# Softmax denominators over every key block on TensorE instead of pair sums on GpSimd, with output biases as products, fillers in the last trip and new order tables

## The chip, the cores and the metric

One core of one Trainium2 chip runs the whole program. The time is device microseconds of one execution; the figure of a kernel is the median of its runs.

## The reference

The input x is 16 sequences of 512 rows of 128. Two layers follow each other, each `x = x + attention(LN(x)) * silu(ffn(LN(x)))`.

```
# layer 0: 16 query heads of 64, one shared key/value head, one null key ahead of the others
q = (xn @ Wq) * 64 ** -0.5;  kv = concat([null_kv, xn @ Wkv])
attn = softmax(where(causal_mask, -max, q @ kv.T));  s = (attn @ kv) @ Wout
g = silu((silu(xn @ wg.T) * (xn @ wu.T)) @ wd.T)       # dequantized int weights
# layer 1: 16 heads of 8, with biases
qkv = xn @ W_qkv + b_qkv
s = (softmax(causal(q @ k.T / sqrt(8))) @ v) @ W_proj + b_proj
s1 = xn @ Win + bin_;  h = relu(s1[..., None] * W1 + b1)
g = silu((einsum(h, W2) + b2) @ Wout + bout)
```

The softmax divides each head's output row by the sum of its exponentials over all keys that the causal mask leaves. That sum is the denominator of which this change speaks.

## The kernel before

One trip of the program handles one sequence. The work is cut into steps with names, and three tables of text (FIRST, BOTH, LAST) say in which order every engine goes through them: FIRST for the start, BOTH for the 15 trips in which layer 0 of sequence i and layer 1 of sequence i-1 are interleaved, LAST for layer 1 of the last sequence. A `+` after a name means the sequence ahead. The digits after a colon are the PSUM banks (0 to 6) that the step's output takes; bank 7 is kept for denominators and for the first layer's output. Every engine works through the same list, does its own part of each step, and waits on semaphores of the banks: TensorE fills a bank, VectorE or ScalarE drains it, then TensorE may fill it again. So the order that stands in the tables decides how much other TensorE work lies between a fill and the next use of that bank.

The steps that matter here, with the line of their TensorE products:

- `sm.0.h.u` (L986): scores of head h with queries on partitions; VectorE (L778) adds the mask and takes each row's maximum, in place in the bank. `sm.1.g.u` (L999) is the same for layer 1, four heads at once in 32-row tiles.
- `st.0.h.u` (L1021, L1022): the scores again with keys on partitions; ScalarE (L553) writes their exponentials into `probs0`; GpSimd (L444) zeroes what the mask hides. A head's exponentials lie there as four key blocks of 512, 384, 256 and 128 query columns.
- After the last part of every second head, GpSimd's `add_keys` (L457) adds key blocks 1, 2 and 3 of two heads onto the columns that they share with block 0, into `key_sum`: three additions of 768, 512 and 256 elements per partition.
- `den.g` (L1086): for a group of four heads, four products of 128 columns on block 0 and four of 384 columns on `key_sum`, each with a 32-column matrix of ones in its own column tile. It waits for `keys_added`, and gives `probs0` back to ScalarE (`probs_used`).
- `denc`: ScalarE copies the denominators from bank 7 into `den_s` (which layer 1 uses as `att_t`). `lt` (L1100): TensorE transposes them; VectorE makes reciprocals (L812 to L823); `rt` (L1107) transposes those back; ScalarE copies them (L491); `norm.p` (L1114) spreads them, VectorE multiplies (L829), `out0.p` (L1124) multiplies by Wout.
- `av0.p` (L1072), `av1.g` (L1174): exponentials times values. `av1.g` also takes four 32-column tiles over key blocks of 512, 128, 384 and 256 columns.
- `vs` (L952): values and null scores, 4 products of 128 columns. `ffo` (L1160) and `proj` (L1202): the last products of layer 1; VectorE then adds their biases in four additions each (L860, L882). `att` (L1194) transposes the attention output, ScalarE copies it (L491) into `att_t`, `proj` reads it.
- The products of `xt`, `prep1` (L910 to L912) and the others open the last trip, LAST.

Matrices in fp32 are multiplied in two instructions each; those cut into two fp32r parts (L910 to L912, L986, L1021, L1022) in one per product.

Of the kernel before, what the change touches and what calls it, by code (L numbers as in the profile page):

```python
# [33 lines left out]
P = 128  # L34
# [48 lines left out]
def steps(text):  # L83
# [10 lines left out]
    ln.0 nx.0 cut.0 xt.0:0 cut.2 kv:1 prep0.0:2 prep0.1:3 vs:4 sm.0.0.0:5 sm.0.0.1:4 sm.0.1.0:6 sm.0.0.2:3 prep0.2:5  # L94
    sm.0.1.1:4 prep0.3:0 sm.0.1.2:6 sm.0.2.0:5 sm.0.2.1:2 sm.0.3.0:6 sm.0.3.1:5 sm.0.2.2:4 sm.0.3.2:6 max.0.0
    sm.0.4.0:5 mt.0.0:1 sm.0.5.0:2 cut.1 sm.0.4.1:3 sm.0.5.1:0 null st.0.0.0:2 st.0.1.0:5 st.0.0.1:1 st.0.1.1:3
    sm.0.6.0:6 st.0.0.2:4 sm.0.6.1:0 st.0.1.2:3 sm.0.4.2:1 sm.0.7.0:4 st.0.2.0:5 sm.0.5.2:2 st.0.3.0:3 sm.0.7.1:6
    sm.0.6.2:5 sm.0.7.2:1 st.0.2.1:4 prep0.4:2 max.0.1 gate.0:0 st.0.3.1:5 st.0.2.2:3 mt.0.1:6 cut.3 av0.0.0:4
    st.0.3.2:3 prep0.5:1 av0.0.1 av0.1.0:2 sm.0.8.0:6 sm.0.8.1:5 up.0:0 av0.1.1 den.0 st.0.4.0:6 sm.0.9.0:1 st.0.5.0:5
    sm.0.9.1:2 sm.0.8.2:0 st.0.4.1:6 st.0.5.1:4 st.0.4.2:1 sm.0.10.0:3 sm.0.9.2:6 st.0.5.2:5 st.0.6.0:2 sm.0.11.0:1  # L100
    st.0.7.0:4 sm.0.10.1:0 prep0.6:2 st.0.6.1:3 st.0.7.1:5 av0.2.0:6 ln.0+ st.0.6.2:4 sm.0.10.2:0 st.0.7.2:2
    sm.0.11.1:3 prep0.7:4 sm.0.11.2:5 max.0.2 gate.1:1 av0.2.1 sm.0.12.0:3 up.1:2 mt.0.2:0 av0.3.0:5 sm.0.13.0:4
    sm.0.12.1:6 nx.0+ av0.3.1 den.1 sm.0.14.0:2 sm.0.15.0:4 sm.0.13.1:0 st.0.8.0:5 st.0.9.0:1 st.0.8.1:3 st.0.9.1:2
    st.0.8.2:4 st.0.9.2:6 st.0.10.0:5 sm.0.12.2:0 st.0.11.0:3 sm.0.13.2:4 sm.0.14.1:2 gate.2:6 sm.0.15.1:0 sm.0.14.2:4
    sm.0.15.2:3 max.0.3 st.0.10.1:5 st.0.11.1:1 st.0.10.2:2 st.0.11.2:6 up.2:1 xt.0+:2 av0.4.0:3 mt.0.3:5 down:1
    av0.4.1 av0.5.0:4 den.2 st.0.12.0:3 st.0.13.0:0 st.0.12.1:6 st.0.13.1:2 st.0.12.2:3 st.0.13.2:5 prep0.0+:1 av0.5.1
    st.0.14.0:0 st.0.15.0:6 st.0.14.1:4 st.0.15.1:2 st.0.14.2:5 st.0.15.2:6 av0.6.0:3 kv+:0 av0.6.1 av0.7.0:1
    prep0.1+:5 av0.7.1 den.3 vs+:2 sm.0.0.0+:5 denc
# [4 lines left out]
    lt:1 prep0.2:6 sm.0.1.0:0 prep0.3:4 sm.0.2.0:3 rt:2 sm.0.0.1:0 norm.0:1 norm.1:2 sm.0.0.2:4 norm.2:3 sm.0.1.1:5  # L113
    sm.0.2.1:6 out0.0 norm.3:1 norm.4:4 out0.1 sm.0.1.2:5 out0.2 sm.0.2.2:0 sm.0.3.0:3 gate.0:6 sm.0.3.1:4 out0.3
    sm.0.3.2:1 norm.5:2 max.0.0 out0.4 norm.6:5 up.0:0 mt.0.0:1 norm.7:4 out0.5 sm.0.4.0:6 out0.6 sm.0.5.0:3
    sm.0.4.1:1 sm.0.4.2:2 sm.0.5.1:0 out0.7 gate.1:6 st.0.0.0:5 st.0.1.0:1 ln.1 up.1:4 st.0.0.1:5 st.0.1.1:6
    st.0.0.2:1 st.0.1.2:3 sm.0.6.0:6 nx.1 gate.2:0 st.0.2.0:4 sm.0.5.2:5 up.2:2 sm.0.6.1:1 xt.1:6 st.0.3.0:3
    st.0.2.1:0 sm.0.7.0:5 st.0.3.1:4 prep0.4:2 sm.0.7.1:1 sm.0.6.2:3 prep1.0:04 v1:6 s1:5 sm.0.7.2:0 down:2 st.0.2.2:4
# [46 lines left out]
class Flow:  # L165
# [6 lines left out]
    def __init__(self, homes, banks, bank_filled, bank_drained):  # L172
# [4 lines left out]
        for (stp, i), home in homes.items():  # L177
# [1116 lines left out]
```

## Time and profile before

| | |
|---|---|
| runs | 2227.12, 2228.79, 2237.76 us; median 2228.79 us |
| profiled execution, its own time | 2225.92 us |
| its span, first to last instruction | 2224.2 us |
| mean granted TensorE clock | 0.986 of full speed |
| TensorE busy | 2120.0 us, 95% |
| VectorE busy | 1681.5 us, 76% |
| ScalarE busy | 1247.6 us, 56% |
| GpSimd busy | 749.7 us, 34% |

The time of the profiled execution is 1.7 us more than the span. A matmul's end in the trace is modelled, and the next one starts before it, so the price of a group is better read from its start to the start of the next one than from busy time.

### The profile page before, as it was taken

Reading aid. Unit: us, or ns where it says so; the run is one execution under the profiler, and the core shown is the slowest. Engines: PE = TensorE matmul, PEld = TensorE weight load, DVE = VectorE, ACT = ScalarE, POOL = GpSimd, SP = SyncE. Lnnn points to the kernel's source line nnn. Section 1 sums busy time; section 2 is a strip of 40 time slices with the busy share of each in tenths; the row PEclk is TensorE's granted clock in tenths of the full one; section 3 lists DMA queues with packets and bytes.
Section 4 is the critical chain, followed back from the end, with each engine's and each line's share of the span. In section 5 each row is a group of like instructions: output and inputs, shape, how many; then the busy total and the mean of one; then the engine's idle time right before and its main releaser. Section 6 shows DMA issues by size and latency. Waiting matters only on the chain. (4 is left out here: it accounts for less than half of the span.)

```text
span 2224.2 us, 45707 instructions
## 1 busy us (share of the span) xinstructions
PE 2120.0 (95%) x15408; PEld 1376.6 (62%) x15408; DVE 1681.5 (76%) x6000; ACT 1247.6 (56%) x2562; POOL 749.7 (34%) x1068
## 2 busy tenths in 40 slices
PE   6999999999999999999999999999999999999977
PEld 4675756657566665756656566565756657566543
DVE  7597786968868597786968868697786968868554
ACT  2556465674646656465564646646465564746634
POOL 4624333342424324333342424424333332424300
PEclk9999999999999999999999999999999999999977
DMA  5221212112121121212102121121212102121000
GB/s 171 62 46 31 70 38 63 38 31 58 38 64 40 50 49 31 69 40 64 37 24 65 39 63 38 48 51 30 67 45 64 38 20 70 38 59 38 23 2 6
DMA packets 86026, 106.51 MB, mean 48 GB/s; under 512 B 13857, under 2 KB 44193, under 8 KB 85665
## 3 DMA queue, kind: packets, MB, share of 16 engines
q1 hardware_dynamic: 84176, 101.31, 18.9%
q8 instruction: 124, 2.03, 0.4%
q10 hardware_dynamic: 1616, 2.28, 0.3%
q14 instruction: 110, 0.89, 0.1%
HBM read 13.36 MB, written 4.19 MB: 8 GB/s over the span
## 5 line engine op out<-in xcount | busy, mean ns | idle before, releaser
L778 DVE CUSTOM_DVE_ANT_0 bank<-bank,res,s_null 128x512 f32<-128x512 f32 (+3 forms) x1024 | 521.0, 552 | 64.9 <-PE bank L986 54.4
L778 DVE CUSTOM_DVE_ANT_0 bank<-bank,res 128x512 f32<-128x512 f32 (+3 forms) x1024 | 467.9, 524 | 66.3 <-PE bank L999 50.1
L444 POOL TENSOR_SCALAR_AFFINE_SELECT probs<-probs 128x256 f32<-128x256 f32 x512 | 196.2, 410 | 782.4 <-ACT probs L553 782.4
L553 ACT ACTIVATE probs<-bank 128x384 f32<-128x384 f32 (+1 forms) x768 | 375.5, 532 | 98.9 <-PE bank L1022 92.1
L565 ACT ACTIVATE probs<-bank 128x384 f32<-128x384 f32 (+1 forms) x768 | 341.0, 540 | 64.1 <-PE bank L1036 61.0
L1021 PE MATMUL bank<-q_two,k_lead 128*128 128x256 f32 (+2 forms) x1024 | 338.4, 346 | 1.5 <-DMA q_max<-max_t 0.7
L1072 PE MATMUL bank<-probs,v 128*64 128x512 f32 (+3 forms) x2048 | 328.4, 444 | 4.7 <-PE bank L1086 2.7
L986 PE MATMUL bank<-k_lead,q_two 128*128 128x256 f32 (+2 forms) x1024 | 299.0, 358 | 30.6 <-DVE rowmax L778 26.6
L1022 PE MATMUL bank<-q_max,k_rest 128*128 128x256 f32 (+2 forms) x1024 | 313.7, 324 | 0.0
L778 DVE DVE_READ_ACCUMULATOR2_ANT rowmax<- 128x1 f32 x2048 | 283.5, 138 | 0.3
L457 POOL TENSOR_TENSOR key_sum<-key_sum,probs 128x512 f32<-128x512 f32 (+1 forms) x256 | 258.4, 1009 | 20.1
L1072 PEld LDWEIGHTS bank<-probs,v 128*64 128x64 f32 x2048 | 127.1, 136 | 201.5 <-issue 175.5
L491 ACT ACTIVATE o<-bank 128x512 f32<-128x512 f32 x192 | 115.8, 603 | 232.8 <-PE bank L1072 142.4
L986 PEld LDWEIGHTS bank<-k_lead,q_two 128*128 128x128 f32 x1024 | 174.9, 189 | 106.4 <-DVE rowmax L778 42.2
L457 POOL TENSOR_TENSOR key_sum<-probs 128x768 f32<-128x768 f32 x128 | 234.6, 1832 | 14.7
L1021 PEld LDWEIGHTS bank<-q_two,k_lead 128*128 128x128 f32 x1024 | 192.6, 188 | 59.4 <-issue 37.9
L1022 PEld LDWEIGHTS bank<-q_max,k_rest 128*128 128x128 f32 x1024 | 193.4, 189 | 7.8
L1174 PE MATMUL bank<-probs,v 128*32 128x512 f32 (+3 forms) x2048 | 167.3, 446 | 2.0 <-ACT probs L565 2.0
L478 POOL TENSOR_TENSOR p_arg<-s_null,rowmax 128x8 f32<-128x8 f32 x128 | 23.8, 207 | 399.7 <-DVE rowmax L778 399.7
L527 ACT ACTIVATE cut<-bank,res 128x512 fp32r<-128x512 f32 x128 | 99.5, 778 | 104.7 <-DVE q_st L757 70.8
L1124 PE MATMUL bank<-wout,o 128*128 128x128 f32 x1024 | 145.6, 278 | 4.1 <-DVE o L829 4.1
L1124 PEld LDWEIGHTS bank<-wout,o 128*128 128x128 f32 x1024 | 134.6, 192 | 12.3 <-DVE o L829 8.0
(147 smaller groups left out, 3128.6 us busy)
## 6 DMA issues: line engine op xcount, KB each, us to landing
q_two<-q_max SPq DMA_DIRECT2D x256, 128.0 KB, 2.3
q_two<-q_rest SPq DMA_DIRECT2D x256, 128.0 KB, 2.3
q_max<-q_max SPq DMA_DIRECT2D x128, 128.0 KB, 2.3
x_t<-x_dram SPq DMA_DIRECT2D x32, 256.0 KB, 2.9
q_max<-max_t SPq DMA_DIRECT2D x256, 4.0 KB
out<-x_t SPq DMA_DIRECT2D x16, 256.0 KB, 2.3
q_st<-max_t SPq DMA_DIRECT2D x128, 8.0 KB
probs<-stg_dram SPq DMA_DIRECT2D x1, 1536.0 KB, 12.3
```

The lines of the kernel that those rows point to most:

```text
L444: last = nc.gpsimd.affine_select(pr[:, j], pr[:, j], [[0, 2], [1, P]], ALU.is_ge, 0.0, base=0, channel_multiplier=-1)
L457: nc.gpsimd.tensor_tensor(total[:, :, 384 - wide:384], (pr[:, :, P:T] if n == 0 else total[:, :, 384 - wide:384]), pr[:, :, at:at + wide], ...
L491: return nc.scalar.activation(out, in_, ACT.Copy)
L553: nc.scalar.activation(probs[0][:, h % GH, a:b], ps[:, 0:b - a], ACT.Exp, scale=float(D0) ** -0.5).then_inc(drained(stp), 1)
L565: nc.scalar.activation(probs[1][:, j, a:b], ps[:, 0:b - a], ACT.Exp, scale=float(D1) ** -0.5).then_inc(drained(name), 1)
L778: last = v.tensor_tensor_reduce(ps[:, at:at + w], ps[:, at:at + w], R("maskq")[:, T - w:T], 1.0, s_null[:, h, qb:qb + 1] if layer == 0 els ...
L986: last = mm(ps[:, at:at + w], q_two[:, slot(h), P * qb:P * qb + P], k_lead[:, 0:w], start=True, stop=True)
L1021: mm(ps[:, o], k_lead[:, ks], queries(q_two[:, slot(h)], qs), start=True, stop=False)
L1022: last = mm(ps[:, o], k_rest[:, h % 2, ks], queries(q_max[:, slot(h)], qs), start=False, stop=True)
L1072: last = mm(ps[D0 * c:D0 * c + D0, P * kb:T], v0[:, kb, :], pr, start=kb == 0, stop=kb == 2, skip_group_check=True)
L1124: last = mm(ps[:, c], o0[:, p, c], wout[:, p, :], start=p == 0 and n == 0, stop=False, skip_group_check=True)
L1174: last = mm(ps[32 * j:32 * j + 32, P * kb:T], v1[:, kb, at:at + 32], pr, start=kb == 0, stop=kb == 2, skip_group_check=True)
```

## The change

Six things change at once.

1. `add_keys` and `key_sum` are gone. `den.g` waits for the mask zeroing alone (`selected`), and takes all four key blocks: 512, 384, 256 and 128 columns, four heads each.
2. The bias of `ffo` rides in row 31 of `wo1`, against a row of ones made by `b2`; the bias of `proj` is one more product of 512 columns (fp32r, a matrix of ones against the bias cut in two parts) that opens the accumulation. VectorE's eight additions per trip are gone.
3. `vs` multiplies 80 columns instead of 128.
4. `denc` waits for the products of `proj` and the drain of `ffo`, not for the end of the earlier sequence's output.
5. The last trip has 20 `warm` steps: 78 products of 512 columns in all into bank 7, whose result nothing reads, from the moment `out0` is drained.
6. All three tables are written anew.

```
-    lt:1 prep0.2:6 sm.0.1.0:0 prep0.3:4 sm.0.2.0:3 rt:2 sm.0.0.1:0 norm.0:1 norm.1:2 sm.0.0.2:4 norm.2:3 sm.0.1.1:5
+    lt:1 gate.0:3 prep0.2:5 sm.0.1.2:4 up.0:0 rt:2 sm.0.3.0:6 gate.1:1 prep0.3:3 up.1:5 norm.0:4 norm.1:0 norm.2:2
...
-                    if u == 2:
-                        add_keys(i, h)
...
-                        act.wait_ge(out_made, count(i - 1, out_made, 1))
+                        act.wait_ge(flow.filled(i - 1, "proj"), nth(i - 1, "proj"))
+                        act.wait_ge(flow.drained(i - 1, "ffo"), after(i - 1, "ffo"))
...
-                    act.wait_ge(biased, count(i, biased, 1))
+                    act.wait_ge(filled(stp), nth(i, stp))
...
-                    for n in range(NB):
-                        last = v.tensor_tensor(ps[:, P * n:P * n + P], ps[:, P * n:P * n + P], R("bp"), ALU.add)
...
+                elif kind == "warm":
+
+                    pe.wait_ge(drained("out0"), after(i, "out0"))
+                    for _ in range(stp[1]):
+                        mm(banks[SUMS][:], wq_lead[:, 0], x_lead[0][:], start=True, stop=True)
...
-                        last = mm(ps[:, P * n:P * n + P], xf[:, P * n:P * n + P], R("vs"), start=True, stop=True)
+                        last = mm(ps[:, P * n:P * n + D0 + H], xf[:, P * n:P * n + P], R("vs")[:, 0:D0 + H], start=True, stop=True)
...
-                    pe.wait_ge(keys_added, count(i, keys_added, 3 * GH // 2 * (g + 1)))
-                    for c, src in ((slice(0, P), probs[0][:, :, 0:P]), (slice(P, T), key_sum[:, GH * (g % 2):GH * (g % 2) + GH, :])):
+                    pe.wait_ge(selected, count(i, selected, GH * (g + 1)))
+                    for kb in range(NB):
                         for j in range(GH):
-                            last = mm(ps[32 * j:32 * j + 32, c], R("onehot")[:, 32 * g:32 * g + 32], src[:, j, :], start=g == 0 and c.start == 0,
-                                      stop=g == NG - 1 and c.stop == T, skip_group_check=True)
+                            last = mm(ps[32 * j:32 * j + 32, P * kb:T], R("onehot")[:, 32 * g:32 * g + 32],
+                                      probs[0][:, j, KOFF[kb]:KOFF[kb] + kw(kb)], start=g == 0 and kb == 0,
+                                      stop=g == NG - 1 and kb == NB - 1, skip_group_check=True)
...
+                    mm(ps[:].rearrange("p (n d) -> p n d", n=NB), ones_two[:], bp_two[:].unsqueeze(1).broadcast_to([P, NB, P]),
+                       start=True, stop=False, skip_group_check=True)
```

The tables decide what stands beside what. On TensorE, this is the end of a trip before the change: the last denominators (L1086), the products of `proj` (L1202), and the transposes of `lt` (L1100).

```order
L1202 MATMUL bank<-res,den_s 128x128 x4
L1072 MATMUL bank<-probs,v 64x384 x2
L1072 MATMUL bank<-probs,v 64x256 x2
L1072 MATMUL bank<-probs,v 64x512 x2
L1072 MATMUL bank<-probs,v 64x128 x2
L1086 MATMUL bank<-probs,res 32x128 x4
L1086 MATMUL bank<-key_sum,res 32x384 x4
L1072 MATMUL bank<-probs,v 64x384 x2
L1072 MATMUL bank<-probs,v 64x256 x2
L952 MATMUL bank<-res,xf 128x128 x4
L986 MATMUL bank<-k_lead,q_two 128x512
L1100 MATMUL bank<-res,den_s 128x128 x4
```

On TensorE after the change, the same end of a trip; L1075 are the denominators, L1184 is `att`, L1191 and L1194 are `proj`, L1090 is `lt`.

```order
L1075 MATMUL bank<-probs,res 32x512 x4
L1075 MATMUL bank<-probs,res 32x384 x4
L1075 MATMUL bank<-probs,res 32x256 x4
L1075 MATMUL bank<-probs,res 32x128 x4
L1184 MATMUL bank<-res,xn 128x128 x4
L975 MATMUL bank<-k_lead,q_two 128x256
L975 MATMUL bank<-k_lead,q_two 128x384
L975 MATMUL bank<-k_lead,q_two 128x256 x2
L975 MATMUL bank<-k_lead,q_two 128x384
L1191 MATMUL bank<-bp_two,ones_two 128x512
L1194 MATMUL bank<-res,den_s 128x128 x4
L1090 MATMUL bank<-res,den_s 128x128 x4
```

`proj` and `lt` were eleven rows apart and now follow each other, with ScalarE's `denc` between them; the denominators grew from two rows to four.

On TensorE at the start of a trip before the change, from `lt` (just ahead of these rows) through `rt` (L1107) to the first `norm` (L1114).

```order
L910 MATMUL bank<-x_lead,wq_lead 128x512
L911 MATMUL bank<-x_lead,wq_rest 128x512
L912 MATMUL bank<-x_rest,wq_lead 128x512
L986 MATMUL bank<-k_lead,q_two 128x512
L910 MATMUL bank<-x_lead,wq_lead 128x512
L911 MATMUL bank<-x_lead,wq_rest 128x512
L912 MATMUL bank<-x_rest,wq_lead 128x512
L986 MATMUL bank<-k_lead,q_two 128x512
L1107 MATMUL bank<-res,rt_in 128x128 x4
L986 MATMUL bank<-k_lead,q_two 128x256
L986 MATMUL bank<-k_lead,q_two 128x384
L1114 MATMUL bank<-cut,sel 128x512 x2
```

On TensorE after the change, the same place; L1097 is `rt`, L894 to L896 are the products of `gate`, `prep0` and `up`.

```order
L894 MATMUL bank<-x_lead,wgu_lead 128x512
L895 MATMUL bank<-x_lead,wgu_rest 128x512
L896 MATMUL bank<-x_rest,wgu_lead 128x512
L894 MATMUL bank<-x_lead,wq_lead 128x512
L895 MATMUL bank<-x_lead,wq_rest 128x512
L896 MATMUL bank<-x_rest,wq_lead 128x512
L975 MATMUL bank<-k_lead,q_two 128x256
L894 MATMUL bank<-x_lead,wgu_lead 128x512
L895 MATMUL bank<-x_lead,wgu_rest 128x512
L896 MATMUL bank<-x_rest,wgu_lead 128x512
L1097 MATMUL bank<-res,rt_in 128x128 x4
L975 MATMUL bank<-k_lead,q_two 128x512
```

Before, the two score products behind `rt` went into bank 0, which the scores four steps ahead had just filled; now the one product behind `rt` goes into bank 6, and gate products stand where scores stood.

On TensorE in the last trip after the change, from the end of `out0` (L1116) into layer 1: L932 are the fillers, L918 the transposes of the normalized rows.

```order
L1116 MATMUL bank<-null_out,rt_f 128x128
L932 MATMUL bank<-x_lead,wq_lead 128x512 x18
L918 MATMUL bank<-res,xn 128x128 x4
L932 MATMUL bank<-x_lead,wq_lead 128x512 x6
L894 MATMUL bank<-x_lead,qk_lead 128x512
```

Before the change nothing stood between these three pieces of work.

## Rows read from the trace of the kernel before

**Rows 1.** The page, busy time by engine, and granted clock in 40 slices.

```profile
PE 2120.0 (95%) x15408; PEld 1376.6 (62%) x15408; DVE 1681.5 (76%) x6000; ACT 1247.6 (56%) x2562; POOL 749.7 (34%) x1068
...
PEclk9999999999999999999999999999999999999977
```

**Rows 2.** Busy time by stretch: PE, PEld, DVE, ACT, POOL, then clock.

```profile
417.00:556.00 139.00, 135.55 (x994) 87.68 (x992) 109.24 (x399) 82.53 (x170) 48.07 (x69) 1.00 0.19 46
...
2132.00:2224.00 92.00, 65.92 (x406) 35.70 (x406) 47.78 (x187) 39.63 (x78) 1.02 (x1) 0.74 0.01 4
```

**Rows 3.** One line's instructions, L941 (one step per trip, two instructions), 1000 to 1200 us.

```profile
L941 PE MATMUL bank<-xf,res x4: 592/594/595, 1034.4 to 1168.4; 128*128 128x512 f32 x4
```

**Rows 4.** Waits of PE, 900 to 1435 us: total, times, longest.

```profile
PE bank L986 <- DVE rowmax L778: 6.7, 12, 1.0
```

**Rows 5.** Timeline of PE, 1013 to 1021 us: start, duration, operation.

```profile
1013.62 1.28 PE L1174 MATMUL bank<-probs,v 128*32 128x512 f32 x16
1014.84 0.50 PE L986 MATMUL bank<-k_lead,q_two 128*128 128x256 f32 x2
...
1019.33 0.43 PE L1086 MATMUL bank<-probs,res 128*32 128x128 f32 x8
1019.58 0.83 PE L1086 MATMUL bank<-key_sum,res 128*32 128x384 f32 x8
1020.34 0.70 PE L919 MATMUL bank<-ident_b,maskk_b 128*128 128x256 bf16 x4
```

**Rows 6.** Groups by line and shape, PE, whole span: count, busy, mean, idle before.

```profile
L986 PE MATMUL bank<-k_lead,q_two 128*128 128x512 f32 x256 | 117.0, 458 | 14.8 <-DVE rowmax L778 10.8 <-issue 2.9
...
L1022 PE MATMUL bank<-q_max,k_rest 128*128 128x512 f32 x256 | 101.0, 395 | 0.0
...
L1086 PE MATMUL bank<-key_sum,res 128*32 128x384 f32 x512 | 53.1, 486 | 0.0
...
L952 PE MATMUL bank<-res,xf 128*128 128x128 f32 x128 | 19.2, 295 | 0.2 <-PE bank L1086 0.2
```

**Rows 7.** Timeline of PE at two places, 1002 and 1055 us.

```profile
1002.29 0.50 PE L986 MATMUL bank<-k_lead,q_two 128*128 128x512 f32 x1
1002.72 1.30 PE L1072 MATMUL bank<-probs,v 128*64 128x512 f32 x8
...
1055.49 0.39 PE L911 MATMUL bank<-x_lead,wgu_rest 128*128 128x512 f32 x1
1055.72 0.39 PE L912 MATMUL bank<-x_rest,wgu_lead 128*128 128x512 f32 x1
```

**Rows 8.** One line, L457: its longest form, and who waited for it.

```profile
L457 POOL TENSOR_TENSOR key_sum<-probs x128: 1807/1836/1888, 42.5 to 2104.8; 128x768 f32<-128x768 f32 x128
...
  PEld bank L1086: 3.5, 16
```

**Rows 9.** Groups by line and shape, DVE, whole span (L860 reads alike).

```profile
L882 DVE TENSOR_TENSOR bank<-bank,res 128x128 f32<-128x128 f32 x64 | 14.3, 292 | 11.4 <-PE bank L1202 11.4
```

**Rows 10.** Timeline of all engines at the last `att`, 2102 to 2104 us.

```profile
2102.31 0.63 PE L1194 MATMUL bank<-res,xn 128*128 128x128 f32 x4
...
2102.97 0.60 ACT L491 ACTIVATE den_s<-bank 128x512 f32<-128x512 f32 x1
...
2103.71 1.30 PE L1072 MATMUL bank<-probs,v 128*64 128x512 f32 x8 [0.78 <-ACT den_s L491]
```

**Rows 11.** Timeline of PE in the last trip, 2129 to 2143 us.

```profile
2134.91 1.11 PE L934 MATMUL bank<-res,xn 128*128 128x128 f32 x4 [5.39 <-DVE xn L720]
...
2138.52 0.63 PE L911 MATMUL bank<-x_lead,qk_rest 128*128 128x512 f32 x1
2138.94 0.63 PE L912 MATMUL bank<-x_rest,qk_lead 128*128 128x512 f32 x1
```

**Rows 12.** One line, L778, after 2140 us, and the same form from 1000 to 1139 us.

```profile
L778 DVE CUSTOM_DVE_ANT_0 bank<-bank,res x64: 326/517/733, 2144.9 to 2195.5; 128x512 f32<-128x512 f32 x16, 128x384 f32<-128x384 f32 x16, 128x128 f32<-128x128 f32 x16, 128x256 f32<-128x256 f32 x16
...
L778 DVE CUSTOM_DVE_ANT_0 bank<-bank,res x70: 321/567/730, 999.9 to 1139.0; 128x512 f32<-128x512 f32 x19, 128x384 f32<-128x384 f32 x18, 128x128 f32<-128x128 f32 x17, 128x256 f32<-128x256 f32 x16
```

More of the change, by code:

```diff
@@ L99 @@
[L99 to L108, printed above, removed]
+    ln.0 nx.0 cut.0 xt.0:0 cut.2 kv:1 prep0.0:2 prep0.1:3 vs:4 sm.0.0.0:5 sm.0.0.1:6 sm.0.1.0:0 sm.0.1.1:1 sm.0.0.2:2
@@ L114 @@
[L114 to L118, printed above, removed]
@@ L129 @@
-    sm.0.13.2:0 st.0.11.2:6 sm.0.15.0:2 st.1.2.2:3451 sm.0.14.1:6 mt.1.3:0 av0.5.0:2 sm.0.15.1:6 av1.2.0:4 sm.0.14.2:5
-    sm.0.15.2:0 av1.2.1 max.0.3 mt.0.3:0 st.1.3.0:5136 av0.5.1 st.1.3.1:4150 den.2 st.1.3.2:3426 ffo:1 xt.0+:0
-    st.0.12.0:3 st.0.13.0:5 av1.3.0:6 st.0.12.1:4 av1.3.1 st.0.13.1:3 st.0.12.2:4 tr.0:2 st.0.13.2:1 tr.1:6
-    st.0.14.0:0 tr.2:4 prep0.0+:5 st.0.15.0:0 st.0.14.1:4 st.0.15.1:3 tr.3:2 prep0.1+:1 st.0.14.2:5 st.0.15.2:3 att:6
-    kv+:0 av0.6.0:6 proj:3 av0.6.1 av0.7.0:1 den.3 av0.7.1 denc vs+:3 sm.0.0.0+:0
+    lt:1 gate.0:3 prep0.2:5 sm.0.1.2:4 up.0:0 rt:2 sm.0.3.0:6 gate.1:1 prep0.3:3 up.1:5 norm.0:4 norm.1:0 norm.2:2
@@ new lines @@
+    gate.2:6 norm.3:1 up.2:3 sm.0.3.1:5 out0.0 norm.4:4 sm.0.2.2:0 out0.1 sm.0.3.2:2 norm.5:6 out0.2 max.0.0
+    sm.0.4.0:1 norm.6:3 out0.3 norm.7:5 out0.4 mt.0.0:4 sm.0.5.0:0 out0.5 sm.0.4.1:2 out0.6 sm.0.5.1:6 sm.0.6.0:1
+    out0.7 ln.1 down:3 sm.0.4.2:5 st.0.0.0:4 st.0.1.0:0 nx.1 st.0.0.1:2 sm.0.6.1:6 st.0.1.1:1 sm.0.5.2:4 sm.0.6.2:3
+    st.0.0.2:0 st.0.1.2:5 st.0.2.0:2 xt.1:1 sm.0.7.0:0 st.0.3.0:6 st.0.2.1:5 sm.0.7.1:4 sm.0.7.2:2 prep0.4:3
+    st.0.3.1:6 prep1.0:15 st.0.2.2:0 max.0.1 st.0.3.2:6 s1:4 av0.0.0:2 sm.1.0.0:3106 av0.0.1 av0.1.0:5 mt.0.1:4
@@ new lines @@
+    sm.1.3.0:2316 den.2 sm.1.3.1:5023 av0.5.1 st.0.12.0:1 st.0.13.0:6 st.0.12.1:5 st.0.13.1:0 st.0.12.2:4
+    sm.1.3.2:1265 st.0.13.2:3 nx.0+ st.0.14.0:0 st.0.15.0:4 st.0.14.1:1 st.1.2.1:2360 av0.6.0:5 mt.1.3:4 st.1.2.2:1236
+    st.0.15.1:0 xt.0+:4 st.0.14.2:1 st.0.15.2:2 av1.2.0:3 av0.6.1 av1.2.1 st.1.3.0:6012 av0.7.0:4 prep0.0+:5
+    st.1.3.1:3601 av0.7.1 st.1.3.2:2356 prep0.1+:0 kv+:1 av1.3.0:4 av1.3.1 vs+:2 tr.0:3 tr.1:5 sm.0.0.0+:6 sm.0.1.0+:0
+    tr.2:1 tr.3:4 sm.0.0.1+:2 sm.0.2.0+:3 den.3 att:5 sm.0.1.1+:6 sm.0.0.2+:0 sm.0.2.1+:1 proj:4 denc
@@ L143 @@
-    sm.1.3.0:4312 av1.1.1 st.1.2.0:0543 sm.1.3.1:6120 st.1.2.1:5436 sm.1.3.2:1524 st.1.2.2:3061 mt.1.3:4 ffo:2
-    av1.2.0:4 av1.2.1 st.1.3.0:3061 st.1.3.1:5243 st.1.3.2:0615 av1.3.0:2 av1.3.1 tr.0:4 tr.1:3 tr.2:0 tr.3:6 att:1
-    proj:5
+    lt:2 rt:3 norm.0:5 norm.1:4 norm.2:6 norm.3:0 out0.0 out0.1 out0.2 norm.4:2 out0.3 norm.5:1 out0.4 norm.6:6 out0.5
+    norm.7:3 out0.6 out0.7 ln.1 nx.1 warm.18.0 xt.1:6 warm.6.1 prep1.0:13 v1:4 s1:0 warm.2.2 sm.1.0.0:5312 warm.3.3
+    ex.0:4 ex.1:5 sm.1.0.1:0346 ex.2:5 ex.3:1 warm.4.4 con.0:5 sm.1.0.2:1403 ex.4:2 ex.5:6 ex.6:2 mt.1.0:0 ex.7:4
@@ L146 @@
+    warm.2.17 tr.0:4 tr.1:1 tr.2:6 tr.3:4 warm.5.18 att:0 warm.2.19 proj:2
 """)
@@ L880, in _ @@
                     ps = bank(stp)
-                    for n in range(NB):
-                        last = v.tensor_tensor(ps[:, P * n:P * n + P], ps[:, P * n:P * n + P], R("bp"), ALU.add)
-                    last.then_inc(dve_chain[1], 1)
-                    dve.wait_ge(dve_chain[1], next(chained[1]))
                     dve.wait_ge(drained("ffo"), after(i, "ffo"))
@@ L1281 @@
                                                     spread.reshape(P, -1)], axis=1)),
-        "st2": np.ascontiguousarray(rows(L0_attn_null_kv)),
+        "st2": np.ascontiguousarray(np.concatenate([rows(L0_attn_null_kv), bp_two, np.ones((P, P), f)], axis=1)),
         "wout": a(L0_attn_Wout),
```

92 lines of the change are left out of this document (48 added, 44 removed).

## Prediction, written before the result was known

> **What bounds the kernel now.** Look first at the page's busy times: TensorE works 2120.0 us, 95% of the span, at a granted clock of nine tenths or more in every slice but the last two; VectorE, the next, has 76% [rows 1]. Then at one steady stretch: of 139 us TensorE is busy 135.55, VectorE 109.24 (79%), GpSimd 48.07 [rows 2]. A trip is about 133.6 us long: from the first of L941's two instructions in one trip to the second in the next it is 134.0 us, and the two of a step are less than their 0.6 us of duration apart [rows 3]. So TensorE stands idle 3.45 us in 139, or 3.3 us per trip, and about half of that has one releaser, VectorE's row maxima: 6.7 us in the four trips of [rows 4], 1.7 per trip. The steady part is therefore a queue of TensorE work with little air in it: what is added to that queue is paid in full, apart from what a new order takes out of the idle time and out of TensorE's own overheads. VectorE, ScalarE and GpSimd work is paid only where TensorE waits for it. The last trip is another matter: from 2132 to 2224 us TensorE is busy 65.9 of 92 us at a granted clock of 0.74 of full [rows 2], so some half of that time is spent at 1.2 GHz and half at 2.4.
>
> **Denominators: the main term.** Before, a group takes 128 + 384 = 512 columns for each of four heads; after, 512 + 384 + 256 + 128 = 1280. From its first start to the next group's start it takes 1020.34 - 1019.33 = 1.01 us now [rows 5]. The same four-tile shape with 512 + 128 = 640 columns, in `av1`, takes 1014.84 - 1013.62 = 1.22 us. That is 0.21 us for 128 columns, or 1.7 ns per column, and about 0.15 us per group that don't depend on columns. The 768 further columns cost 1.3 us. An upper bound is two `av1` halves, 2 x 1.22 = 2.44 us less 1.01, 1.43 us, which pays the fixed part twice; in the new order the four blocks stand in one run, so I take 1.32. The 512 instructions of L1086 [rows 6], eight to a group, are 64 groups: **+85 us**, between 83 and 92.
>
> **What the removed sums give back.** GpSimd loses its longest work (1.84 us for the first of three additions, [rows 8]), but TensorE waited for those sums only 3.5 us in 16 waits [rows 8], about all of it in the idle time that is counted below. I set nothing for it here. If the cover were gone, those 3.5 us are its whole price.
>
> **Biases and values.** The bias product of `proj` is one more fp32r product of 512 columns per trip, and such a product holds the queue for 1055.72 - 1055.49 = 0.23 us [rows 7]: 16 x 0.23 = **+4 us**. The bias of `ffo` costs no instruction. VectorE loses 14.3 + 14.3 us of additions in the whole span [rows 9], 1.8 us per trip. That lies behind TensorE's 95% except at the very end, where four of them (0.9 us) stand on the path to the last store. `vs` with 80 columns: its 128 instructions are busy 19.2 us [rows 6]; by columns 48/128 of that goes, 7 us, and if the weight load sets their pace nothing does. Taking **-2 us**.
>
> **The new order, twice.** First, TensorE pays when the tile shape changes. A score product of 512 columns between a 32-row and a 64-column group holds the queue for 1002.72 - 1002.29 = 0.43 us where one among its like holds it 0.23 [rows 7]: 0.1 us for each of its two edges; with what the neighbours lose at the same edges, up to 0.2. Counted over one trip of the program's own order, before has 90 such changes and after 81. Nine times 0.15 us in 15 trips: **-20 us**, between -13 and -27. Second, the waits. The scores behind `rt` no longer go into a bank that VectorE has just been given, which is a place where one of the waits of up to 1.0 us in [rows 4] can stand, and a trip that is longer for TensorE and 1.8 us shorter for VectorE leaves VectorE at some 75%. I take 2.0 of the 3.3 us of idle time per trip out. One wait is new: `lt` now stands right behind `proj`, and between them ScalarE must copy the denominators into the buffer that `proj` reads. What that pattern costs is seen at the last `att`: four short products, a 0.60 us copy, and TensorE 0.78 us idle before the next [rows 10]. Behind `lt` queue the gate products and, through VectorE's reciprocals, `rt` and the whole normalization. Net -2.0 + 0.8 = -1.2 us per trip, 15 trips: **-18 us**. Bounds: all idle time gone and nothing new, -50; nothing gone, +12.
>
> **The last trip.** At 0.74 of full clock, 65.9 us of busy time would be 65.9 x 0.74 = 49 us at full clock: 17 us is the most that fillers can give. They are 78 products at 0.23 us, 18 us, put into 26 us of idle time. The first 18 take 4.1 us where TensorE waits 5.39 us for the normalized rows [rows 11], so they fit; the product after it, which now starts 2138.94 - 2138.52 = 0.42 us behind its neighbour, would take the 0.23 of the steady part. `lt`, `rt` and `norm` get no filler, and some fillers stand ahead of work that is ready. I take two thirds, -12, and the 0.9 us of additions: **-13 us**. Bounds: -18, and +17 if the clock gains nothing and every filler delays. The Trainium skill says the same of the cause ("TensorE: Matmul & The Clock Gate", section "Why this matters for your kernels": gaps in TensorE's work bring it back to the half rate, so matmuls should stay back to back); the trace agrees as far as 0.74 in a stretch with 28% idle goes.
>
> **The sum.** Own time 2225.9 + 85 + 4 - 2 - 20 - 18 - 13 = 2261.9. The median of the runs shown, 2228.8, lies 2.9 above that execution, less than the terms are known to; I predict **2262 us**, 1.5% over the median. With all costs at their low bounds the sum is 2225.9 + 83 + 4 - 7 - 27 - 50 - 18 = 2211; with all at the high ones 2225.9 + 92 + 4 - 13 + 12 + 17 = 2338.
>
> **Rivals.**
>
> *Faster: the order takes out what the busy time hides.* Without the two order terms the sum is 2299.9. To come 0.5% (11 us, about what this measurement tells from no change) below the median, 2217.7, the order must return 82 us, 5.5 per trip. Idle time and edges hold 3.3 + 1.8 = 5.1. For it: waits shorter than a matmul's modelled tail count as busy. L986 at 512 columns is busy 117.0/256 = 0.46 us apiece, its like L1022 101.0/256 = 0.39 [rows 6], and only L986 waits for VectorE. Against it: the order would have to leave next to no wait at all, with a new one of 0.8. At 6.5 per trip it gives 2202.
>
> *No change.* The order returns 4.0 to 5.5 us per trip: 2218 to 2240, say 2230. That is nearly all idle time and all nine changes.
>
> *Much slower.* The new tables fit no better than the old: edges -13, waits +12, and the fillers cost as much as the clock gains: 2225.9 + 85 + 4 - 2 - 13 + 12 + 0 = 2312.
>
> *VectorE freed from GpSimd.* If GpSimd's two-input additions slowed VectorE's passes, their end would speed VectorE up and empty the idle time: at most -50 us instead of -18, 2230. Against it: the maxima of the last trip, when GpSimd does nothing (1.02 us of 92, [rows 2]), take at most 733 ns, those of the steady part, where it is busy a third of the time, 730 [rows 12]. The Trainium skill has this rule ("GPSIMD Engine Reference", section "Key points": GpSimd shares its SBUF interfaces with VectorE, with contention where VectorE reads two SBUF inputs). The maxima read PSUM and SBUF, and the trace shows no contention for them.
>
> **How the numbers follow.** The forecast (2240 to 2290) gets 0.55, much slower 0.11: together 0.66 for slower. No change 0.18, with the freed VectorE (0.03) in it. Faster 0.16. The range cuts a tenth at each end: below, into the faster case, 2205; above, into the much slower one, 2300. The likeliest case alone spans 2240 to 2290.
>
> **What the next profile would show.** The denominator groups start to next start about 2.3 us (right), or under 2.0 (the columns are cheaper than I think). A trip from one L941 to the next of 135.5 to 137 us; under 133.6 makes the forecast wrong, and then TensorE's idle time and the time held by L986's like must have fallen by more than 4 us per trip. An idle gap of 0.6 to 0.9 us ahead of `lt` for ScalarE in every trip. GpSimd's busy time down by more than the 128 x 1.84 = 235 us of the first additions. In the last 92 us a granted clock above 0.9, and the whole of it some 12 us shorter; a clock above 0.9 with no shorter stretch would mean that the fillers ate their own gain.

## Result and the profile after

The changed kernel takes **2210.07 us** (median of 4 runs, 2206.15 to 2211.93); the kernel before, run beside it, took 2227.95 (median of 4). The ratio is 0.9913, with a 95% interval of 0.9897 to 0.9929: about 0.9% faster. The prediction said 2262 us and slower. 2210 lies inside its range, 2205 to 2300, near the low end, where its rival *Faster: the order takes out what the busy time hides* stood (2202).

The page of the changed kernel, busy times and granted clock as in [rows 1]:

```profile
PE 2136.1 (97%) x16526; PEld 1419.2 (64%) x16526; DVE 1624.2 (73%) x5875; ACT 1241.0 (56%) x2562; POOL 258.6 (12%) x684
...
PEclk8999999999999999999999999999999999999999
```

TensorE has 1118 more matmuls than in [rows 1] and is busy only 16 us longer. GpSimd lost 491 us of busy time. The clock no longer falls at the end.

The same by stretch, columns as in [rows 2]; the second stretch is the last 92 us:

```profile
417.00:556.00 139.00, 136.24 (x1088) 89.16 (x1087) 105.21 (x390) 79.57 (x164) 15.69 (x42) 1.00 0.20 49
2118.00:2210.20 92.20, 75.89 (x523) 44.19 (x521) 49.88 (x188) 39.34 (x78) 1.01 (x1) 0.96 0.02 5
```

In the steady stretch TensorE is idle 2.8 of 139 us, where it was 3.45 [rows 2]. That is no large change. The last stretch has the fillers in it and runs at 0.96 of full clock, where it had 0.74.

A trip, by the `kv` line that answers to [rows 3]:

```profile
L925 PE MATMUL bank<-xf,res x4: 590/592/594, 1030.1 to 1162.7; 128*128 128x512 f32 x4
```

From 1030.1 to 1162.7 is 132.6 us, against 134.0 in [rows 3]. The prediction had 135.5 to 137 here, and said that under 133.6 would make it wrong.

TensorE's timeline at one group of denominators, which answers to [rows 5]:

```profile
1006.40 2.36 PE L1075 MATMUL bank<-probs,res 128*32 128x512 f32 x32
1008.69 0.56 PE L988 MATMUL bank<-k_st,q_st 32*128 32x256 f32 x8
```

A group now holds the queue for 2.29 us, where it held it 1.01. Summed over all 64 groups, from first start to next start, that is 152.7 us against 68.5: +84.2, and the prediction's term was +85. So the price was real, the trip became shorter all the same, and the rest of the change must have returned more than that price.

TensorE's waits in the stretch of [rows 4]:

```profile
PE bank L1090 <- ACT den_s L477: 2.9, 4, 0.7
PE bank L975 <- DMA q_max<-q_max: 2.7, 4, 1.3
PE bank L1184 <- PE bank L1075: 1.3, 4, 0.3
PE bank L1097 <- DVE rt_in L814: 1.3, 4, 0.3
```

The wait of 6.7 us for VectorE's row maxima [rows 4] is gone from the list of the first-layer scores (now L975). `lt` (L1090) waits for ScalarE's denominators in each of the four trips, 0.7 us a time, as forecast. Together these four lines are 2 us per trip. By the mean of the 15 trips, TensorE's recorded idle time fell from 3.4 to 2.3 us per trip, about the net 1.2 that the prediction took. Most of what came back is not in the list of waits, and was never in the list before either. The groups of [rows 6] show a piece of it (L975 was L986, L1011 was L1022):

```profile
L975 PE MATMUL bank<-k_lead,q_two 128*128 128x512 f32 x256 | 107.4, 440 | 14.0 <-DMA q_max<-q_max 9.8 <-issue 3.5 <-PE bank L1075 0.3
L1011 PE MATMUL bank<-q_max,k_rest 128*128 128x512 f32 x256 | 101.0, 395 | 0.0
```

The line that waits for VectorE's drained banks lost 9.6 us of *busy* time with the same 256 instructions. Its like, which doesn't, kept its 101.0 to the tenth.

The pieces are larger if a step is read from its start to the start of the next one, so that it includes whatever TensorE waits in between. Per trip, the first-layer scores (L986, all shapes) then fell from 14.55 to 12.45 us, the transposes of `rt` from 1.63 to 0.41, the shortest form of the layer-1 scores (L999, 256 columns) from 3.18 to 2.25 and the products of `ex` (L1143) from 3.14 to 2.22. The prediction had said that a trip this short needs more than 4 us from idle time and L986's like. They gave 3.2 at most; the rest came from other steps.

### The profile page after: what moved, and what is told of

Same layout as the page of the kernel before. It is cut to its first block, busy times and chain, and to the rows that moved or that the text cites. A ratio compares the mean times of both kernels' runs of the same rounds, so it can differ in the third digit from the quotient of the medians.

```text
span 2210.2 us, 47402 instructions
## 1 busy us (share of the span) xinstructions
PE 2136.1 (97%) x16526; PEld 1419.2 (64%) x16526; DVE 1624.2 (73%) x5875; ACT 1241.0 (56%) x2562; POOL 258.6 (12%) x684
## 4 chain that ended last, share of the span: by engine, by line
PE 79%; DVE 6%; SPq 4%; ACT 4%; DMA 3%; issue 3%; DVEq 0%; POOL 0%; ACTq 0%; POOLq 0%
PE bank L1061 12%; PE bank L1010 8%; PE bank L975 7%; PE bank L1011 6%; PE bank L1164 6%; PE bank L1075 6%; PE bank L1114 5%; PE bank L1025 3%; PE bank L988 3%; PE bank L894 3%; PE bank L896 3%; PE bank L895 3%; DMA q_max<-q_max 2%; DVE bank L769 2%; PE bank L1046 2%
## 5 line engine op out<-in xcount | busy, mean ns | idle before, releaser
L769 DVE CUSTOM_DVE_ANT_0 bank<-bank,res,s_null 128x384 f32<-128x384 f32 (+3 forms) x1024 | 509.6, 552 | 36.1 <-PE bank L975 35.0
L1010 PE MATMUL bank<-q_two,k_lead 128*128 128x256 f32 (+2 forms) x1024 | 331.3, 339 | 0.7 <-DMA q_max<-max_t 0.6
L1011 PE MATMUL bank<-q_max,k_rest 128*128 128x256 f32 (+2 forms) x1024 | 314.8, 324 | 0.0
L975 PE MATMUL bank<-k_lead,q_two 128*128 128x256 f32 (+2 forms) x1024 | 282.3, 351 | 14.0 <-DMA q_max<-q_max 9.8
L769 DVE DVE_READ_ACCUMULATOR2_ANT rowmax<- 128x1 f32 x2048 | 288.4, 141 | 0.3
L1011 PEld LDWEIGHTS bank<-q_max,k_rest 128*128 128x128 f32 x1024 | 193.2, 189 | 12.6
L975 PEld LDWEIGHTS bank<-k_lead,q_two 128*128 128x128 f32 x1024 | 171.5, 191 | 39.9 <-DMA q_max<-q_max 16.2
L740 DVE TENSOR_TENSOR q_rest<-bank,q_max 128x512 fp32r<-128x512 f32 x128 | 87.8, 686 | 135.9 <-ACT q_max L477 135.9
L1164 PE MATMUL bank<-probs,v 128*32 128x512 f32 (+3 forms) x2048 | 162.6, 442 | 2.2 <-ACT probs L551 2.1
L1075 PE MATMUL bank<-probs,res 128*32 128x512 f32 (+3 forms) x2048 | 150.7, 435 | 0.0
L1114 PE MATMUL bank<-wout,o 128*128 128x128 f32 x1024 | 144.6, 277 | 0.0
L1114 PEld LDWEIGHTS bank<-wout,o 128*128 128x128 f32 x1024 | 136.0, 192 | 7.2 <-DVE o L820 2.6
L1075 PEld LDWEIGHTS bank<-probs,res 128*32 128x32 f32 x2048 | 61.5, 110 | 93.5 <-issue 80.6
```

Of the source, the lines that this page charges most:

```text
L769: last = v.tensor_tensor_reduce(ps[:, at:at + w], ps[:, at:at + w], R("maskq")[:, T - w:T], 1.0, s_null[:, h, qb:qb + 1] if layer == 0 els ...
L975: last = mm(ps[:, at:at + w], q_two[:, slot(h), P * qb:P * qb + P], k_lead[:, 0:w], start=True, stop=True)
L1010: mm(ps[:, o], k_lead[:, ks], queries(q_two[:, slot(h)], qs), start=True, stop=False)
L1011: last = mm(ps[:, o], k_rest[:, h % 2, ks], queries(q_max[:, slot(h)], qs), start=False, stop=True)
L1075: last = mm(ps[32 * j:32 * j + 32, P * kb:T], R("onehot")[:, 32 * g:32 * g + 32], probs[0][:, j, KOFF[kb]:KOFF[kb] + kw(kb)], start=g == 0 ...
L1114: last = mm(ps[:, c], o0[:, p, c], wout[:, p, :], start=p == 0 and n == 0, stop=False, skip_group_check=True)
```

## Experiments

The question was where some 100 us came back, of which the sum had only 51. Two theories at first. **A**: the denominators cost about what their columns take, and the new tables return it. **B**: columns are cheap where TensorE waits anyway, and the tables do little. Later runs take A apart. A trip below is from one `lt` to the next, mean of the 15.

**Old tables.** The changed kernel with the three tables of before (so without fillers; the text of the tables is left out here).

```
-FIRST, BOTH, LAST = (tables of the changed kernel)
+FIRST, BOTH, LAST = (tables of the kernel before)
```

> The changed kernel with the three order tables of before (so without fillers); all other edits stay. Theory A, the new order pays for the denominators: the four-block denominators cost 84 us, the bias product 4, and the old order returns nothing, so the time is 2228 + 84 + 4 - 2 = about 2314 us, a trip of 139. Theory B, the removed key sums and VectorE additions had themselves been holding TensorE up, and the order matters little: 2210 to 2235 us, a trip of 132 to 134.

Measured 2304.09 us, ratio to before 1.0344 (1.0328 to 1.0359). A trip takes 138.6 us. The change without its tables is 77 us slower than before; the tables decide the sign. B falls.

**Key sums back.** The changed kernel, its tables kept, with GpSimd's sums and the denominators of before.

```
+        key_sum = sb("key_sum", [P, 2 * GH, 384])
...
+                    if u == 2:
+                        add_keys(i, h)
...
-                    pe.wait_ge(selected, count(i, selected, GH * (g + 1)))
-                    for kb in range(NB):
+                    pe.wait_ge(keys_added, count(i, keys_added, 3 * GH // 2 * (g + 1)))
+                    for c, src in ((slice(0, P), probs[0][:, :, 0:P]), (slice(P, T), key_sum[:, GH * (g % 2):GH * (g % 2) + GH, :])):
```

> The changed kernel with GpSimd's key sums and the 128 + 384 column denominators put back; tables, fillers and biases stay as in the change. Theory A with the sums ready in time: 2210 - 84 = 2126 us, a trip of 127.5. Theory A with the sums late, since the new tables place the denominators for exponentials that are only masked: each group waits up to 4 us for the last pair's three additions, 2126 to 2210 + 20, and a wait of L1090's like on GpSimd shows in the trace. Theory B: 2228 us or more, with GpSimd as the releaser.

Measured 2230.60, ratio 1.0008 (0.9994 to 1.0021). It has 84 us fewer columns than the changed kernel and takes 20 us longer. Its waits, 900 to 1435 us:

```profile
PE bank L1092 <- POOL key_sum L460: 8.4, 4, 2.1
PE bank L1106 <- DVE rowmax L786: 3.5, 4, 0.9
PE bank L1200 <- DVE xn L880: 3.4, 4, 1.1
PE bank L992 <- DMA q_max<-q_max: 3.3, 5, 1.2
```

At one group of denominators per trip (L1092) TensorE now stands 2.1 us for GpSimd's sums, and other waits have grown around it. The new tables and the sums don't go together as they stand. The time fits both theory B and the upper end of theory A with late sums, so this run doesn't decide between them.

**No fillers.** The changed kernel without its `warm` steps (one of eight changed lines shown).

```
-    norm.7:3 out0.6 out0.7 ln.1 nx.1 warm.18.0 xt.1:6 warm.6.1 prep1.0:13 v1:4 s1:0 warm.2.2 sm.1.0.0:5312 warm.3.3
+    norm.7:3 out0.6 out0.7 ln.1 nx.1 xt.1:6 prep1.0:13 v1:4 s1:0 sm.1.0.0:5312
```

> The changed kernel without the 78 fillers of the last trip. Theory A of the fillers: they give back what the half clock costs, 7 to 12 us, so 2217 to 2222 us and a granted clock near 0.75 after 2118 us. Rival: the shorter last trip comes from the new LAST table and the missing bias additions, and the fillers eat what they give: 2207 to 2212 us.

Measured 2218.51, ratio 0.9957 (0.9945 to 0.9970). So the fillers give 8.4 us, and the tables without them 2304.1 - 2218.5 = **85.6 us**. The last 92 us of this run, columns as in [rows 2]:

```profile
2126.00:2218.30 92.30, 66.11 (x407) 35.04 (x407) 44.93 (x172) 39.84 (x78) 0.00 (x0) 0.68 0.02 4
```

With the same tables the granted clock is 0.68 without fillers and 0.96 with them.

**Denominators alone.** The kernel before, with its own tables, denominators over all key blocks, no key sums, nothing else.

```
-                    pe.wait_ge(keys_added, count(i, keys_added, 3 * GH // 2 * (g + 1)))
+                    pe.wait_ge(selected, count(i, selected, GH * (g + 1)))
```

> The kernel before with one edit: no key sums on GpSimd, denominators over all four key blocks, the old tables. Theory A: every one of the 64 groups is 1.3 us longer on a full TensorE, 2228 + 84 = 2312 us. Theory B, the key sums had been on the path without showing as waits: 2228 to 2250 us.

Measured 2300.25, ratio 1.0327 (1.0313 to 1.0341): +72.7 us. The other edits together are then 2304.1 - 2300.3 = 3.8. So the result splits into 2227.95 + 72.7 + 3.8 - 85.6 - 8.4 = 2210.5. Each step is the difference of two neighbouring runs, so the sum closes by itself; it shows the sizes and proves nothing about causes. The 72.7 are net: by TensorE's queue the denominators take 82 us more in this run than before, and what GpSimd's sums had cost went away with them.

**Where 85.6 us come from.** First a comparison of the page's busy row. Both programs, old tables and new ones without fillers, hold the same 16448 matmuls. The row of the old tables:

```profile
PE 2204.1 (96%) x16448; PEld 1417.0 (62%) x16448; DVE 1645.3 (71%) x5875; ACT 1249.9 (54%) x2562; POOL 258.6 (11%) x684
```

and that of the new ones without fillers:

```profile
PE 2129.5 (96%) x16448; PEld 1415.2 (64%) x16448; DVE 1624.3 (73%) x5875; ACT 1241.7 (56%) x2562; POOL 259.6 (12%) x684
```

With spans of 2302.1 and 2218.3 us TensorE is idle 98 and 89 us, so 75 of the 84 us by which the spans differ are recorded as busy time of identical work. Weight loads took the same, 1417.0 and 1415.2. The durations of the single matmuls add up to only 31 us less in the new order; the rest is that they overlap more. The Trainium skill says that matmul busy share is no good measure of how close TensorE is to its limit, since pipelined matmuls look smaller in a trace ("Perfetto Trace Analysis", section "Identifying the Most-Contended Engine"). These two rows agree that it is no good measure, by 75 us; here it errs the other way, with more busy time for the same work.

**Row maxima cut short**, under old and new tables (both without fillers).

```
-                            last = v.tensor_tensor_reduce(ps[:, at:at + w], ps[:, at:at + w], R("maskq")[:, T - w:T], 1.0,
+                            last = v.tensor_tensor_reduce(ps[:, at:at + 32], ps[:, at:at + 32], R("maskq")[:, T - w:T - w + 32], 1.0,
```

> The changed kernel with the old tables, and VectorE's row maxima over 32 keys only (so VectorE drains those banks in a third of the time or less); exponents are scaled by a thousandth so that they stay finite. If the old tables lost their time at banks that VectorE had not drained, most of the 85.6 us between old and new tables (2304.1 against 2218.5) goes: this run and the next lie within 30 us of each other. If the loss is TensorE's own at changes of tile shape, the two stay 60 us or more apart, and this one stays near 2290.

> The changed kernel with the new tables and without fillers, with the same short row maxima and scaled exponents. Waits theory: it gains little, since the new tables leave little to wait for, 2200 to 2215 us. Shape theory: the same, and the run before it stays 60 us or more above.

Measured 2246.22 with the old tables (ratio 1.0075, 1.0060 to 1.0090) and 2193.21 with the new (0.9836, 0.9821 to 0.9851). The old order gains 57.9 us, the new one 25.3, and the two now stand 53.0 apart, not 85.6: more than the 30 of the waits theory, less than the 60 of the shape theory. The new order also gained more than expected (2193 against 2200 to 2215). So 33 us of the difference are TensorE waiting for VectorE: for banks that the maxima drain, and for what stands behind the maxima in VectorE's own queue. In the list of waits of the run with the old tables and full maxima, this is what stood for it in four trips:

```profile
PE bank L973 <- DVE rowmax L767: 6.6, 13, 1.0
```

and with short maxima:

```profile
PE bank L973 <- DVE rowmax L767: 1.9, 4, 0.5
```

This line fell by 4.7 us in four trips, 1.2 per trip. A trip fell from 138.6 to 134.8 us, by 3.8. All of TensorE's recorded idle time fell from 3.2 to 1.3 us per trip, by 1.9. So about half of what VectorE cost TensorE stood in no recorded wait or gap.

**The price of a shape change.** The changed kernel without fillers, and ahead of each of the 128 `prep0` steps a product of 256 columns whose result is overwritten: once on the full array, like its neighbours, and once in a 32-row tile, which raises the changes of tile shape in the program from 1291 to 1505.

```
+                    mm(bank(stp)[:, 0:256], wq_lead[:, h], x_lead[0][:, 0:256], start=True, stop=True)
```

```
+                    mm(bank(stp)[:, 0:256], wq_lead[0:32, h], x_lead[0][0:32, 0:256], start=True, stop=True)
```

> The changed kernel without fillers, with one more product of 256 columns in the full array ahead of each of the 128 query steps, into the bank that the step then overwrites. It adds columns and no change of tile shape (1291 as without it): 128 x 0.118 = 15 us, 2234, or less where TensorE waited there anyway.

> The same 128 products of 256 columns, but in a 32-row tile: 1505 changes of tile shape instead of 1291. Shape theory in full (the old tables have 139 more changes, which then cost 0.6 us each): 130 us over the run before it. At the 0.1 to 0.2 us per change that the rows show: 21 to 43 us over it, and then only 14 to 28 of the 85.6 us between the tables are edges and the rest is waits.

Measured 2221.78 and 2252.80 (ratios 0.9964, 0.9951 to 0.9977, and 1.0105, 1.0088 to 1.0122). The 31.0 us between them are 214 changes: **0.145 us each**. In TensorE's queue the dummy and the product behind it take 32 us more, so next to nothing of that price was absorbed. The old tables make 1430 changes and the new 1291. At the same price 139 x 0.145 = 20 of the 85.6 us are shape changes. This is an estimate: the pair priced changes between the full array and a 32-row tile, and the tables also change others. The Trainium skill has the mechanism ("TensorEngine Tiling (Array Packing)", section "Key Properties": changing the tiling mode drains TensorE); the pair agrees and adds the price. The first run says something else too: 128 products of 256 columns are 15 us at 0.23 us for 512 columns [rows 7]. They take those 15 us in the queue at their place, and the time rose by 3.3, or 1.6 by the ratios, which is no clear difference from the run without them. TensorE's other steps together got shorter by nearly as much, so most of these columns took time in which it would otherwise have waited.

**ScalarE's exponentials cut short as well**, under both tables.

```
+                    e = b if i == 0 else a + 32
-                    nc.scalar.activation(probs[0][:, h % GH, a:b], ps[:, 0:b - a], ACT.Exp,
+                    nc.scalar.activation(probs[0][:, h % GH, a:e], ps[:, 0:e - a], ACT.Exp,
```

> The old tables with VectorE's maxima over 32 keys (as before, exponents scaled down), and from the second trip on ScalarE's exponentials only over 32 columns of each part, so the probabilities keep values of the first trip: times of waits only. Old and new tables stood 85.6 us apart with full passes and 53.0 with short maxima, of which shape changes are 139 x 0.145 = 20. Theory A (the other 33 us are TensorE waiting for banks that ScalarE's exponentials, or VectorE's later passes behind them, give back late): this run gains more than the new tables with the same edit, and the two come to 20 to 30 us apart; this one about 2205 to 2225. Theory B (the 33 us are chains of short steps, such as the reciprocals ahead of rt and the transfers, which no shorter pass shortens): they stay 45 to 55 apart.

> The new tables without filling products, with the same two edits: maxima over 32 keys, and exponentials over 32 columns from the second trip on. Theory A: 2180 to 2193, 20 to 30 us under the old tables with the same edits. Theory B: 45 to 55 us under them.

Measured 2214.11 and 2176.42 (ratios 0.9927, 0.9901 to 0.9953, and 0.9759, 0.9737 to 0.9781): 37.7 us apart. Neither theory has its number. Of the 53.0, 15.3 went with ScalarE's passes (some 5 of them in the last trip); 37.7 less 20 of shape changes, some 17 us, did not go with any shorter pass. Among the largest pieces of it by line, start to next start, are the transposes of `rt` (1.15 us per trip in the old order, 0.41 in the new), behind VectorE's reciprocals, and the products of `ex` (2.74 and 2.07). That these two chains are the cause was read from the traces and not tried.

**Key sums, placed late.** An attempt at a better version: GpSimd's sums over all four blocks (block 0 copied), in a ring of three pairs of heads; ScalarE's next group waits for the pair it overwrites, not for the denominators; `den.0` to `den.2` stand later in the tables, two of them directly behind layer-1 products in tiles of the same shape.

```
+        key_sum = sb("key_sum", [P, 3, 2, T])
...
-                        act.wait_ge(probs_used, count(i, probs_used, h // GH))
+                        act.wait_ge(keys_added, count(i, keys_added, 4 * (h // 2 - 1)))
...
-    sm.1.2.1:4530 av1.0.1 st.0.8.0:1 sm.0.12.2:6 st.0.9.0:4 st.0.8.1:5 sm.0.13.0:2 st.0.9.1:1 sm.0.14.0:3 st.0.8.2:4
+    sm.1.2.1:4530 av1.0.1 den.1 st.0.8.0:1 sm.0.12.2:6 st.0.9.0:4 st.0.8.1:5 sm.0.13.0:2 st.0.9.1:1 sm.0.14.0:3 st.0.8.2:4
```

> The changed kernel with key sums on GpSimd again, this time over all four blocks (block 0 is copied, so a group's denominators take 512 columns a head instead of 1280), each pair of heads freed for ScalarE when its own sum is done, and den.0 to den.2 moved later in the tables, two of them behind products of layer 1 in the same 32-column tiles. Theory A (the 84 us of columns are real, and the earlier run with key sums lost them again only because TensorE stood at the denominators, and ScalarE behind them, until late sums came): 2210 - 83 us of columns - 8 to 13 us for 4 to 6 fewer shape changes a trip + up to 25 us of new waits = 2115 to 2145 us. Theory B (the key sums cost what they save wherever the denominators stand, through what GpSimd takes from VectorE or holds back in the buffers): 2200 to 2230 us.

Measured 2240.94, ratio 1.0048 (1.0030 to 1.0067): slower than both kernels. Theory A's range is missed by 96 us and theory B's by 11. The waits for the sums are gone; these came instead, in the same four trips:

```profile
PE bank L1201 <- DVE xn L882: 4.4, 4, 1.1
PE bank L1007 <- DVE k_st L767: 3.6, 4, 0.9
PE bank L1107 <- DVE rowmax L788: 3.6, 4, 0.9
```

The denominators take 5.0 us per trip, where they take 9.5 in the changed kernel. By start to next start, the layer-1 scores (L1007) take 3.5 us more in two of their shapes, the transposes of the maxima another 1.0.

GpSimd's additions also hold VectorE. One place in this run's timeline, just ahead of the layer-1 row maxima:

```profile
1018.40 1.82 POOL L455 TENSOR_TENSOR key_sum<-probs 128x768 f32<-128x768 f32 x1
1019.19 1.06 DVE L717 TENSOR_SCALAR var_e<-mv 128x4 f32<-128x4 f32 x1
```

VectorE's `var_e` pass takes 0.17 us when no addition runs. Here it takes 1.06 and ends within 0.03 us of the end of the addition, in 14 trips alike. The `xn` passes (L730, 0.34 us as a rule) are held too, one in most trips, up to 1.85 us. Over the span that is 12 and 22 us more of VectorE time than in the changed kernel. The run *Key sums back* has the same, with 12 and 37.

**The same with short maxima.** The edit of the earlier pair in this kernel.

> The run with the later key sums again (2240.9 us), with VectorE's maxima over 32 keys and the exponentials scaled down: times of waits only. The new tables without fillers gained 25 us by that edit (2218.5 to 2193.2). Theory A (VectorE's maxima are what TensorE stood waiting for once its denominator columns were gone, at the layer-1 scores, so the columns come back when the maxima are short): at least 80 us, 2110 to 2160 us. Theory B (the key sums themselves hold TensorE up, through GpSimd's lag and the buffers it holds): about the same 25 to 35 us as without sums, 2205 to 2215 us.

Measured 2160.68, ratio 0.9690 (0.9662 to 0.9719): 80.3 us less than with full maxima, just outside theory A's range of times (2110 to 2160) and at its least gain. Two lines of its waits, 900 to 1435 us:

```profile
PE bank L1007 <- DVE k_st L767: 3.7, 4, 0.9
PE bank L1107 <- ACT den_s L494: 2.7, 4, 0.7
```

So cutting VectorE's maxima gives 80 us once the denominators are short, and 25 us in the new order with long ones. That fits a simple picture: the long denominators stand where TensorE would otherwise wait for VectorE. But the maxima are not all of the 80: with them short, the `xn` passes no longer meet GpSimd's additions (0.38 us in the mean, against 0.54 with full maxima), which alone is 21 us of VectorE time. The new tables without sums or fillers take 2193.2 with short maxima, some 2185 if the 8.4 us of fillers hold there too. The 4.5 us per trip that the denominators lost, and 27 fewer shape changes, are worth 24 us in all against that, and the rest stays in waits such as the 0.9 us for `k_st` per trip, which the short maxima didn't touch. What GpSimd's work costs TensorE through VectorE was not separated. The maxima themselves don't get slower by it: the first layer's maximum over 512 keys takes 749 ns in the late-sums run with full maxima, and 751 in the changed kernel, which has no sums. The passes `var_e` and `xn` do, as shown above.

## Why the prediction was wrong

**Right**, by the rows and runs: the denominators' columns (+84.2 measured in TensorE's queue, +85 forecast); the shape change (0.145 us measured, 0.15 taken); the new wait of `lt` (0.7 us per trip, 0.8 forecast); the small edits (3.8 us measured for all of them, +4 - 2 - 0.9 forecast); GpSimd's busy time (down 491 us, over 235 forecast); the clock of the last trip (0.96). The last trip's gain was smaller than forecast: fillers 8.4 us of about 12, and the stretch from the last `lt` to the end 7.5 us shorter of some 12.

**Looked at too narrowly** was the rival *VectorE freed from GpSimd*. It was set aside by the maxima alone, and for them it was right. Another pass was held in the kernel before:

```profile
L707 DVE TENSOR_SCALAR var_e<-mv x32: 169/170/980, 7.2 to 2132.4; 128x4 f32<-128x4 f32 x32
```

It took up to 0.98 us where its median is 0.17, and 0.17 throughout in the changed kernel: 11 us of VectorE time in all. How much of that TensorE paid was not tried. It is one part of what the sums' removal gave, for which the prediction set nothing.

**The step that failed** is in "The new order, twice", its second half: "I take 2.0 of the 3.3 us of idle time per trip out", net -18 us for the waits, with -50 as its bound. It took the recorded idle time for all the time that TensorE waits. The idle time itself fell about as forecast (1.1 us per trip). The tables returned 85.6 us, of which some 20 are the shape changes, right in size, and 65 are waits, 4.1 per trip, against 18 forecast. The bound of -50 was wrong too, and for the same reason. 33 of the 65 went when VectorE's maxima were cut and 15 when ScalarE's exponentials were cut after that; 17 stay with chains that no run isolated. Most of it was recorded as busy: identical work took 2204.1 us of busy time under one order and 2129.5 under the other, 75 us of which the shape changes can be at most some 20.

That the time lies in the range, and close to the 2211 of all costs at their low bounds, is luck. That sum has 50 us of waits and 18 for the last trip; the runs have 65 and 8.4, and 72.7 for the denominators in place of 83.

**A row pointed there.** The rival *Faster* quoted it: 0.46 us for a score product that waits for VectorE and 0.39 for its like that doesn't [rows 6]. It gave the direction and not the size: 458 against 395 ns for 256 products is 16 us. It was set aside because the order would have had to "leave next to no wait at all". It left 2.8 us of idle time in 139, hardly less than before. The rival asked for a return of 82 us, 5.5 per trip, and got its 2202 at 6.5. The runs show 85.6 us, or 5.7 per trip of its 15, for the tables, and besides that a net denominator price of 72.7 in place of 85 in the old order.

**"What is added to that queue is paid in full"** was right for the denominators and wrong for the dummies. In the old order 82 us of denominators cost 72.7, and that difference includes what the sums had cost. In the new order 15 us of dummy columns raised the time by 3.3, within its scatter. Taking 84 us of columns out again made the kernel 20 to 31 us slower in the two forms tried, but both put GpSimd's sums back, with waits and held VectorE passes of their own. So a queue that is 96% busy by the records had room, at least at the dummies' place.

## What to carry to other kernels

Don't cap what a new order can return by TensorE's idle time: in this kernel most of the waiting that the order removed was recorded as busy. A group that waits for a drained bank and has a longer mean than its like is a sign of them, but that difference undercounts (16 us for L986 at 512 columns, which says nothing of the 65). Read each step from its start to the start of the next one, and compare that with the same step where nothing is waited for. An order and the work that it places belong together: the denominators alone cost 73 us, the order with the old sums gave nothing, both together, with the fillers, gained 18. Price a change of tile shape by a pair of dummy products, and a suspected wait by cutting the pass that it waits for. Look at every form of the passes on an engine, not the longest alone, before you say that another engine doesn't slow it.

## What the runs showed of the hardware

- A change of TensorE's tile shape costs 0.145 us (31.0 us for 214 changes between the full array and a 32-row tile, with the columns kept the same).
- The recorded busy time of TensorE holds waits: two orders of the same matmuls differ by 75 us of it, of which some 20 can be shape changes, at the same weight-load time (1417.0 and 1415.2 us).
- VectorE's passes `var_e` and `xn` last until a running GpSimd addition ends: 1.06 us in place of 0.17 and 1.85 in place of 0.34, their ends within 0.03 and 0.09 us of its end. The row maxima don't (749 ns with sums, 751 without).
- Of 15 us of extra full-array columns per program, 3.3 us appeared in the median time, which is within the scatter of the runs.
- The granted clock of the last 92 us was 0.74 before [rows 2], 0.68 with the new tables and 0.96 with the 78 filler products as well. The stretch from the last `lt` to the end took 111.6, 114.7 and 104.1 us, though with fillers TensorE is busy some 10 us more in its last 92.
